# Attention and soft experts on one core: where small VectorE and ScalarE work and one W1 product stand in the order

### What is the reference?

```python
def attn(x, Wq, Wk, Wv, Wo, head_scale):
    q, k, v = ...                                # 16 heads, 4 groups, rotary on q and k
    scores = jnp.where(causal, (q @ k.T) * scale, min)
    return ((softmax(scores) @ v) * head_scale) @ Wo

def ffn(x, gamma, beta, mu, scale, W1, b1, W2, b2):
    x_ln = (x - mean) / jnp.sqrt(var + LN_EPS) * gamma + beta
    x_n, mu_n = _l2norm(x_ln, -1) * scale, _l2norm(mu, 0)
    logits = jnp.einsum('bnd,des->bnes', x_n, mu_n)
    dispatch = softmax(logits, axis=1)
    combine = softmax(logits.reshape(B, N, E * S), axis=-1)
    slot_in = jnp.einsum('bnd,bnes->besd', x_ln, dispatch)
    h = gelu(slot_in @ W1 + b1)
    slot_out = h @ W2 + b2
    return jnp.einsum('bsd,bns->bnd', slot_out.reshape(B, E * S, D), combine)

x = _layernorm(x + attn(x, ...))
x = _layernorm(x + ffn(x, ...))
```

### What does the change do?

In attention: the inversion of mu's norms goes from step 6 to step 5 of head 12. The eight row statistics of head 16 go from two a step in steps 5 to 8 to one a step in steps 1 to 8, each waiting for the output window that it reads. In head 17 the first inversion goes from step 6 to 5, the second root from step 6 to 9, the second inversion from step 9 to step 0 of head 18, and the first `row_centre` from step 0 to 1. In the experts: the first fold of unit 2 goes from step 5 to the end of step 4, ahead of unit 0's two outputs; the `finish` and statistics of row tile 7 of the first sequence go from step 26 to step 27, beside the peaks, and `vary_3` from step 26 to step 33.

```diff
-        if H == 12 and n == 6:
+        if H == 12 and n == 5:
             plan.append(("mu_inv",))
         r = H - first
-        if r == 0 and 5 <= n < 9:
-            plan.extend([("row_stats", 2 * (n - 5)), ("row_stats", 2 * (n - 5) + 1)])
+        if r == 0 and 1 <= n < 9:
+            plan.append(("row_stats", n - 1))
         if r == 0 and n == 9:
             plan.extend([("row_vary",), ("row_std_1",)])
-        if r == 1 and n == 6:
-            plan.extend([("row_inv_1",), ("row_std_2",)])
+        if r == 1 and n == 5:
+            plan.append(("row_inv_1",))
         if r == 1 and n == 9:
+            plan.append(("row_std_2",))
+        if r == 2 and n == 0:
             plan.append(("row_inv_2",))
         if 2 <= r < 2 + pairs:
             j = r - 2
-            if n == 0:
+            if n == (0 if j else 1):
                 plan.append(("row_centre", j))
...
                 if kind == "row_stats":
                     (t,) = which
-                    dve.wait_ge(done["add_output"], count("add_output", HEADS - 1, 3))
+                    dve.wait_ge(done["add_output"], count("add_output", HEADS - 1, t // 2))
...
-            finish(0, {experts + 3: (1,), experts + 7: (4,)}.get(s, ()))
+            finish(0, {experts + 3: (1,), experts + 7: (4,), experts + 11: (7,)}.get(s, ()))
...
         if j == 1 and live:
             put(("gathered", s // 2))
+            if u > 1:
+                fold(u + 1, 0)
             if u:
-                fold(u + 1, 0)
                 fold(u + 1, 1)
...
         if j == 0:
+            if u == 1:
+                fold(2, 0)
             spread(v - 1, (6, 7))
             if ripe and not last_unit:
                 put(("output", v, 0))
...
-            finish(0, {experts + 2: (0,), experts + 6: (3,), experts + 10: (6, 7)}.get(s, ()))
-            if s == experts + 10:
+            finish(0, {experts + 2: (0,), experts + 6: (3,), experts + 10: (6,)}.get(s, ()))
+            if s == total + 1:
                 put(("vary_3", 0, 0))
-            if s == total + 1:
                 put(("std_3", 0, 0))
```

### Where does the old version spend its time?

How to read it: one execution, slowest core, us unless ns; L and a number is a source line. 1 busy time by engine, 2 the same in 40 slices (tenths; PEclk the granted TensorE clock), 3 DMA queues, 4 the chain that set the end, 5 groups by cost and what they waited for, 6 DMA issues and landing times. The chain is left out here.

```text
span 1187.7 us, 23557 instructions
## 1 busy us (share of the span) xinstructions
PE 1135.0 (96%) x8096; PEld 1043.9 (88%) x8096; DVE 805.2 (68%) x1899; ACT 790.4 (67%) x1653; POOL 709.8 (60%) x485
## 2 busy tenths in 40 slices
PE   5899999999999999999999999999989999999997
PEld 4799999999998998899999999998779889898886
DVE  4575676665667657666766766677587665777767
ACT  2576766676675667668777666765477895676555
POOL 2677667766774765678785577550165864466431
PEclk9899999999999999999999999999999999999999
DMA  3231121111211111221111211110110100100002
GB/s 102 70 127 46 32 59 45 33 28 50 51 35 33 45 33 28 49 54 33 32 46 32 59 46 36 28 28 1 41 33 19 41 19 15 37 24 24 10 10 72
DMA packets 48789, 47.57 MB, mean 40 GB/s; under 512 B 13080, under 2 KB 43288, under 8 KB 48416
## 3 DMA queue, kind: packets, MB, share of 16 engines
q1 hardware_dynamic: 48384, 45.99, 15.0%
q10 hardware_dynamic: 288, 0.07, 0.0%
HBM read 24.03 MB, written 2.10 MB: 22 GB/s over the span
## 5 line engine op out<-in xcount | busy, mean ns | idle before, releaser
L536 PE MATMUL ring<-kT,qT 128*128 128x384 f32 (+5 forms) x1152 | 244.1, 347 | 3.1 <-ACT exps L701 2.6
L701 ACT ACTIVATE exps<-ring,neg_max 128x128 f32<-128x128 f32 (+7 forms) x256 | 189.4, 743 | 55.8 <-DVE neg_max L845 54.8
L845 DVE CUSTOM_DVE_ANT_0 ring<-ring,hidden 128x128 f32<-128x128 f32 (+7 forms) x256 | 191.6, 769 | 21.6 <-PE ring L536 20.6
L718 ACT ACTIVATE exp_parts<-turned 128x512 fp32r<-128x512 f32 x192 | 114.6, 597 | 133.6 <-PE turned L551 113.4
L536 PEld LDWEIGHTS ring<-kT,qT 128*128 128x128 f32 x1152 | 185.8, 189 | 14.4 <-issue 3.8
L572 PE MATMUL mix<-exp_parts,v_parts 128*128 128x256 f32 x1152 | 184.2, 295 | 0.4 <-DVE exp_parts L863 0.4
L551 PE MATMUL turned<-ident,exps 128*128 128x128 f32 x1152 | 178.5, 273 | 4.5 <-DVE exp_parts L863 3.7
L551 PEld LDWEIGHTS turned<-ident,exps 128*128 128x128 f32 x1152 | 141.3, 141 | 22.8 <-issue 3.6
L863 DVE TENSOR_TENSOR exp_parts<-turned,exp_parts 128x512 fp32r<-128x512 f32 x192 | 131.9, 687 | 29.6 <-ACT exp_parts L718 29.4
L572 PEld LDWEIGHTS mix<-exp_parts,v_parts 128*128 128x128 f32 x1152 | 149.2, 190 | 0.6 <-DVE exp_parts L863 0.6
L973 POOL TENSOR_TENSOR cos_part<-taken,cos_sb 128x1024 f32<-128x1024 f32 x38 | 91.3, 2403 | 94.6 <-ACT taken L669 94.6
(11 more groups left out here) (225 smaller groups left out, 2178.6 us busy)
## 6 DMA issues: line engine op xcount, KB each, us to landing
rotated<-taken SPq DMA_DIRECT2D x76, 256.0 KB, 3.7
raw_q<-in_L_attn_Wq_dram SPq DMA_DIRECT2D x32, 128.0 KB, 3.6
raw_o<-in_L_attn_Wo_dram SPq DMA_DIRECT2D x32, 128.0 KB, 3.3
ffn_mu_next<-in_L_ffn_mu_dram SPq DMA_DIRECT2D x28, 128.0 KB, 2.6
y_sb<-in_L_attn_x_dram SPq DMA_DIRECT2D x2, 1024.0 KB, 7.2
exps_and_mu<-in_L_ffn_mu_dram SPq DMA_DIRECT2D x1, 2048.0 KB, 9.1
ffn_w_sb<-in_L_ffn_W_dram SPq DMA_DIRECT2D x8, 256.0 KB
ffn_w_sb<-in_L_ffn_W_dram SPq DMA_DIRECT2D x14, 128.0 KB, 2.6
```

Of the source, the lines that this page charges most:

```text
L536: last = nc.tensor.matmul(ring_cols(item, half * BANK, piece), qT[:, H % QUERIES, a, i * P:(i + 1) * P], kT[:, G % 2, m, half * piece:(hal ...
L701: nc.scalar.activation(dst, tile, ACT.Exp, bias=neg_max[:, H % 2, i:i + 1], scale=-1.0, accum_out=row_sum[:, H % 2, i:i + 1]).then_inc(don ...
L718: nc.scalar.activation(exp_parts[:, slot % HELD, 0, :], turned[:, n % 2, :], ACT.Copy).then_inc(done[kind], 1)
L845: nc.vector.tensor_tensor_reduce(tile, tile, later, -1.0, 3.0e38, ALU.add, ALU.min, neg_max[:, H % 2, i:i + 1]).then_inc(done[kind], 1)
```

### How long did it take before?

| | |
|---|---|
| median of 3 runs | 1190.53 us (1190.1 to 1190.68) |
| the profiled execution's own time | 1189.53 us |
| its span | 1187.7 us |
| TensorE (PE) busy | 1135.0 us, 96% |
| VectorE (DVE) busy | 805.2 us, 68% |
| ScalarE (ACT) busy | 790.4 us, 67% |
| GpSimd (POOL) busy | 709.8 us, 60% |
| mean granted TensorE clock | 0.991 |
| twelve projection products (L510) at 499.47 us | 3.00 us |
| ScalarE idle before the second root (L609), for VectorE's L781 | 1.78 us |
| a table load of ScalarE | 1.28 us |

### What happened to the run time?

About level: a run takes 0.22% less time than it did.

| | before | after |
|---|---|---|
| median, 10 runs each | 1190.01 us | 1186.43 us (1184.7 to 1188.66) |
| ratio of the two | | 0.9978, 95% interval 0.9969 to 0.9987 |
| the profiled execution's own time | 1189.53 us | 1187.53 us |
| its span | 1187.7 us | 1185.7 us |

The kernel became faster by 0.22%, with an interval of 0.13% to 0.31% (1.5 to 3.7 us). The medians differ by 3.6 us and the two spans by 2.0 us. The profiled execution of after started 0.9 us later, so without that the spans would differ by 2.9 us. The 2.0 us between the two spans are the sum of parts of up to 5.9 us. They are seen when the same instruction is looked up in both traces: in attention ScalarE's exponential of a head's last tile, in the experts its exponential of each expert. The table gives the start of such marks, and how far the trace of after is ahead (minus) or behind.

The account below looks back on a forecast made before the run. TensorE was taken to bound both parts (96% busy), so only its waits and their effect on its clock count. Gains of 5.8 us against a fold loss of 4.2 us gave -1.6 us: 1188.9 us, range 1186.0 to 1191.8.

Parts of the forecast that it names:

- The second root: Head 17: with the root at step 9, TensorE's waits and half-clock projection products go; about 3.6 us gained.
- The statistics: Head 16: one row statistic instead of two ahead of VectorE's low part shortens TensorE's 1.45 us wait; about 0.8 us gained.
- the last finish: Experts, unit 6's end: 1.9 us of VectorE work leaves the path ahead of a 0.90 us wait; 0.9 us gained.
- The inversion in head 12: Head 12: moving the small inversion may return 0.5 us.
- The early fold: Experts, unit 2's first product before unit 0's outputs: second output waits for its bank; net loss about 4.2 us.
- what comes back: Experts, step 5: the 1.67 us product that left and the 0.6 us wait there are regained against the fold's loss.
- The case that the prediction named as the strongest way to a faster time: Experts' bank wait costs under 3 us as steps behind absorb it, and all attention waits vanish; then 1186.5 us.

### Why the time fell in the predicted range, and which two terms missed

1186.4 us was measured, 1188.9 us forecast with a range of 1186.0 to 1191.8, and "no change" was held likelier than "faster" (0.51 to 0.37). The kernel is faster by 0.22%: 3.6 us by the medians, where 1.6 us were forecast.

**The main cause of the outcome** is that TensorE's waits at three places in attention vanish or shrink, against one new wait of 6.67 us in the experts. With one line moved, the inversion of mu's norms in head 12, the kernel before took 1185.5 us instead of 1190.1; with the second root's moves alone 1185.4 us instead of 1189.1. With the early W1 product ("fold") taken back to its old place the changed kernel took 1180.6 us instead of 1186.4. In the traces the parts are -3.8 (inversion), -0.8 (statistics), -3.3 (root), -0.65 (last finish) and +5.85 us (fold), together -2.7 us of the 2.9 by which the traces differ; the start of the execution, which varies, was 0.9 us later. That the medians differ by 3.6 us and not 2.9 is not explained; their interval, 1.5 to 3.7 us, holds both.

**The second root: right.** The argument was that ScalarE holds the root, with a table load on either side, ahead of the exponentials, that this delays those that free score banks, and that step 9 hides it; 3.6 us were forecast. With the root's moves alone the kernel gave back 3.4 us between heads 17 and 18: the wait of 1.95 us fell to 0.25 us, and the twelve products behind it went back from 4.35 to 2.98 us.

**The statistics and the last finish: right.** Forecast 0.8 and 0.9 us; the traces show 0.6 to 0.8 and 0.65 us. With the statistics alone the time did not change clear of the spread (1188.6 us instead of 1189.1), and the last finish was not run alone, so both sizes rest on traces. TensorE's wait in head 16 fell from 1.45 to 0.6 us because one statistic of about 0.55 us, not two, stands ahead of the low part.

**The inversion in head 12: mis-sized, 0.5 us forecast, 3.8 us measured.** The prediction put 0.5 us on moving it, without a reason, and did not look at its six operations. One of them, a product of 16 columns, took 2.31 us, since it began 0.09 us after a GpSimd product of 2.38 us and ended with it. With that one product done by ScalarE, and all others left in place, TensorE's wait fell from 1.65 to 0.28 us, and 2.9 us were gained up to head 13; with all six a step earlier it was 3.8 us. Nearly half of the cost, about 1.7 us by the estimate from the clock, was not waiting but slow work behind it: the eight transposes behind the two waits took 1.94 us instead of 1.06 us, and 6 us went at a mean granted clock of 0.72. That a half clock can follow such waits stood in the rows of head 17, and it was not looked for here.

**The early fold: the mechanism was right, the size was off, 4.2 us forecast, 5.85 us measured.** The forecast was that the second of unit 0's two outputs would wait for the bank that this product fills, as VectorE empties it only behind its running maximum. So it was: the emptying ran at 877.14 us, after a maximum of 3.27 us. With the emptying ahead of the maximum and the product in the same early place, the wait of 6.67 us fell to 0.82 us and the kernel took 1181.4 us. Two steps of the sum were wrong.

The first is the clock behind the wait, on which no term was put. Counted from the exponential of step 5, the turn behind the outputs came 7.2 us later than before (879.98 - 871.41 against 879.85 - 878.50), where 6.65 us had been forecast: the second output ran at half the granted clock (2.04 us, against 1.10 us with the emptying ahead). The turn behind it did so too (1.91 against 1.04 us), which ate into what comes back.

The second is what comes back. The prediction took off the 1.67 us of the product that left step 5 and a wait of 0.6 us there, 2.3 us in all (by its own numbers that leaves 4.4 us, not 4.2). Both stand behind the twelve logits products in TensorE's order, and TensorE did not set the pace there. With the product back in step 5 the logits took 3.00 us instead of 4.41, and with it early but its bank emptied in time an idle time of 1.57 us was filled. Both times the next exponential came 10.8 to 10.9 us after the last, as before, since VectorE's copies and maxima fill that stretch. So work taken off TensorE there is worth nothing. The 1.4 us that did come back (7.2 - 5.85) are of another kind. In the changed kernel VectorE has its maximum behind it when the turn starts, stands idle 2.61 and 2.28 us for TensorE, and the stretch goes at the pace of the turn and the logits at half clock (1.91 and 4.42 us).

The two errors, 3.3 us too little gain and 1.65 us too little loss, partly cancel. That the time fell within the range is in part luck: with the error on the inversion alone the same sum would have given 1185.6 us, below the range. The case that the prediction named as the strongest way to a faster time gave 1186.5 us, close to what was measured, but by a bank wait that costs under 3 us, and it cost 5.85.

### What carries over to other kernels?

Before small work is moved on VectorE, look at how long each piece takes beside its size: a piece that takes microseconds for a few columns may be held by something beside it, and moving it by one step can be worth as much as all else. Where an item goes earlier on one engine, follow the buffer it fills to the engine that empties it, and give that emptying its place too; here the same product cost 5.8 us or nothing that the times show, by its place in VectorE's order. Ask of every wait what the clock did afterwards, and of every gain whether the engine that is relieved sets the pace there.

### What did the runs show of the hardware?

A small VectorE product between SBUF operands (16 columns) lasted as long as the GpSimd product beside it: 2.31 us beside one of 2.38 us, 0.78 us beside one of 0.73 us. Large operations too: of the experts' running maxima (128 x 1024) in the kernel before, the seven that begin amid a row of GpSimd's products of 1024 columns take 2.8 to 3.3 us, and the others, among them three that begin in the last 0.1 us of such a row, 1.2 to 1.4 us. Not every operation is held: a reciprocal of 16 columns took 0.25 us beside a GpSimd product of 0.74 us, and a low part, which reads one operand from PSUM, took 0.68 us beside one of 2.37 us.

The Trainium skill, SBUF — State Buffer, section SBUF: two separate sides, says that VectorE and GpSimd share a pair of ports which one of them locks for a whole instruction while the other "fully blocks", and that whichever starts first gets it; of VectorE's operations it names those in a 2-port mode and those with two SBUF inputs. The traces agree for the product of 16 columns in step 6 (GpSimd first, 0.09 us ahead). They agree also where VectorE was first: in the kernel before, the maximum at 856.96 us kept its 1.23 us, and the GpSimd product that began at 857.31 us, 0.35 us after it, took 1.48 us where the same product takes 0.75 us elsewhere. In step 5 they do not settle who was first: VectorE's record begins 0.02 us ahead of GpSimd's (358.39 and 358.41 us), and still it was VectorE's product that lasted to the end of the other.

TensorE's clock after the same wait differs from one profiled execution to another. Four kernels keep the second root of head 17 in its old place. After a wait of 1.95 or 1.96 us there, the twelve products took 4.35, 4.58 and 4.57 us in the kernel before, in the one with only the inversion moved and in the one with only the statistics moved, and 2.99 us in the one with the inversion's last product on ScalarE. After a wait of 1.56 or 1.57 us in step 5 of the experts, the logits took 4.4 to 4.6 us in four kernels and 3.00 us in two (the one with only the inversion moved, and the changed one with the early product taken back). Where TensorE sets the pace, that is about 1.4 to 1.6 us. Each kernel has one trace, so whether executions of one kernel differ in this way is not shown. The Trainium skill, TensorE: Matmul & The Clock Gate, section What's actually happening, says that the monitor behind the gate runs on its own beat, which a kernel does not start; the traces fit that, and no run here was made to test it.
